# DLRM tower: interaction products staged bank by bank and transposed through memory, with a 5-step linear stage

**Profiler page.** How to read it: one execution, slowest core, us unless ns; L and a number is a source line. 1 busy time by engine, 2 the same in 40 slices (tenths; PEclk the granted TensorE clock), 3 DMA queues, 4 the chain that set the end, 5 groups by cost and what they waited for, 6 DMA issues and landing times.

```text
span 1165.3 us, 12848 instructions
## 1 busy us (share of the span) xinstructions
PE 680.5 (58%) x3847; PEld 534.5 (46%) x3847; DVE 581.1 (50%) x1124; ACT 481.4 (41%) x1459; POOL 401.6 (34%) x436
## 2 busy tenths in 40 slices
PE   4235446748194671946548383573918548288887
PEld 4123334627073371734527163361716427166764
DVE  4226536538175462735447172562727446188750
ACT  2005524536154352533436162452525436157753
POOL 6736261341606235070431607135070532600000
PEclk9558777959697795977869787796968869789998
DMA  8101010000101000010000101000010000100000
GB/s 310 25 16 20 10 23 8 12 19 6 25 2 21 9 12 19 0 25 5 16 14 5 25 0 24 6 10 19 2 26 1 18 12 7 23 1 1 1 1 1
DMA packets 15585, 22.55 MB, mean 19 GB/s; under 512 B 7461, under 2 KB 8127, under 8 KB 15039
## 3 DMA queue, kind: packets, MB, share of 16 engines
q0 software_dynamic: 13312, 13.66, 6.0%
q1 hardware_dynamic: 2240, 8.50, 2.0%
HBM read 22.12 MB, written 0.01 MB: 19 GB/s over the span
## 4 chain that ended last, share of the span: by engine, by line
PE 35%; another core or an unknown queue 26%; ACT 19%; issue 14%; DVE 6%; SPq 0%; DMA 0%; DVEq 0%; ACTq 0%
ACT zd L898 14%; PE bank_z L697 10%; PE bank_z L685 8%; ACT mixed L922 4%; PE bank_b L656 2%; PE bank_z L759 2%; PE bank_z L646 2%; PE bank_d L748 2%; PE bank_b L732 1%; PE bank_c L656 1%; PE bank_c L732 1%; PE bank_c L733 1%; PE bank_b L733 1%; DVE mixed L402 1%
## 5 line engine op out<-in xcount | busy, mean ns | idle before, releaser
L574 POOL DMA_INDIRECT rows<-in_table,ids x416 | 397.6, 956 | 135.0 <-issue 122.8
L898 ACT COPY zd<-bank_z 32x96 f32<-32x96 f32 (+3 forms) x768 | 194.3, 253 | 281.8 <-remote 167.6
L392 DVE COPY zd<-bank_z 32x96 f32<-32x96 f32 (+3 forms) x384 | 103.0, 268 | 231.0 <-remote 164.5
L646 PE MATMUL bank_z<-ident,rows 128*128 128x128 f32 x208 | 45.3, 348 | 291.6 <-ACT zd L898 222.5
L646 PEld LDWEIGHTS bank_z<-ident,rows 128*128 128x128 f32 x208 | 33.8, 183 | 313.3 <-issue 152.9
L568 POOL TENSOR_TENSOR ids<-ids_all,row_base 128x26 int32<-128x26 int32 x16 | 3.8, 236 | 477.3 <-DVE scaled L472 474.3
L697 PE MATMUL bank_z<-wl,zd 128*128 128x512 f32 x288 | 155.3, 672 | 6.4 <-ACT zd L898 6.4
L685 PE MATMUL bank_z<-r_vec 128*128 128x133 f32 x1024 | 139.4, 296 | 27.6 <-ACT zd L898 16.8
L685 PEld LDWEIGHTS bank_z<-r_vec 128*128 128x128 f32 x1024 | 135.3, 207 | 32.3 <-ACT zd L898 16.8
L906 ACT ACTIVATE y_sq<-y 128x512 f32<-128x512 f32 x128 | 75.2, 625 | 90.5 <-DVE y L414 90.4
L732 PE MATMUL bank_b<-mixed,proj_hi 128*128 128x512 f32 x64 | 47.4, 740 | 89.5 <-DVE y L414 50.8
(11 more groups left out here) (114 smaller groups left out, 1018.4 us busy)
## 6 DMA issues: line engine op xcount, KB each, us to landing
rows<-in_table,ids POOLq DMA_INDIRECT x416
wl<-in_wl SPq DMA_DIRECT2D x1, 2304.0 KB
dense_t<-in_dense_t SPq DMA_DIRECT2D x1, 2048.0 KB
w<-in_w SPq DMA_DIRECT2D x1, 1280.0 KB
wsi_b<-in_wsi_b SPq DMA_DIRECT2D x1, 1248.0 KB
w<-in_w SPq DMA_DIRECT2D x1, 512.0 KB
mask_b<-in_mask_b SPq DMA_DIRECT2D x1, 288.0 KB
ids_all<-in_ids SPq DMA_DIRECT2D x1, 208.0 KB, 2.4
```

Of the source, the lines that this page charges most:

```text
L392: ins = v.tensor_copy(to, src)
L574: nc.gpsimd.indirect_dma_start(rows[par][:, c, D * blk:D * (blk + 1)], None, io["table"], bass.IndirectOffsetOnAxis(ap=ids[par][:, n:n + 1 ...
L646: mm = pe.transpose(bank_t[g % 2][:, n * P:(n + 1) * P], rows[par][:, c, :], ident[:])
L898: ins = nc.scalar.copy(to, src)
```

**Old kernel.**

| | before |
|---|---|
| median of 3 runs | 1177.59 us |
| profiled execution | 1167.13 us, span 1165.3 us |
| PE busy | 680.5 us (58%) |
| DVE busy | 581.1 us (50%) |
| ACT busy | 481.4 us (41%) |
| POOL busy | 401.6 us (34%) |
| mean granted TensorE clock | 0.801 of full |
| chain that ended last | PE 35%, another core or an unknown queue 26%, ACT 19%, issue 14%, DVE 6% |
| of it by line | copies to `zd` on ACT 14%, linear matmuls 10%, interaction matmuls 8% |

**Task.**

```python
# B=2048 rows, 26 tables gathered into e: (B, 26, 64); E=128, PROJ=32, MAXD=512, 33*32/2 = 528 pairs
x = layer_norm(dense_t @ Wd.T, gd, bd)                          # (B, 128)
y = layer_norm(einsum('bnd,ed->bne', e, Ws), gs, bs)
y = layer_norm(einsum('bne,pn->bep', y, Wsi), gsi, bsi)
y = swapaxes(y, 1, 2)                                           # (B, 32, 128)
T = concatenate([x[:, None, :], y], axis=1)                     # (B, 33, 128)
Z = einsum('bnd,bmd->bnm', T, T)
Zflat = Z[:, TRIL_I, TRIL_J]                                    # the 528 products below the diagonal
z = layer_norm(Zflat @ Wl.T, gl, bl) * (arange(512) < 384)
h = relu(concatenate([z, dense], 1) @ W_top1 + b_top1)
h = relu(h @ W_top2 + b_top2)
return h @ W_top3
```

**Modification.** The interaction's columns are put in another order (ones, x, the 32 y, one column of padding: 35 items by 4 samples, 140 columns), so that every PSUM bank is copied whole, all 128 partitions in one copy, into a staging tile `zs`. ScalarE takes two banks of a batch and VectorE two: 12 copies per tile in place of 72. SyncE then writes `zs` to device memory with 4 DMAs, one per sample of the quad, waits for them, and reads 7 blocks of products back into `zd` with 7 DMAs, each block at its own partitions. A block holds 5 items and only the rows that the triangle needs, so the linear stage takes 5 steps in place of 9. The linear matmuls wait for these loads, and they stand at other places in PE's order; the samples of a tile are dealt to quads by a stride of 32, through the order of the ids on the host.

```diff
-ZCOLS = OTHERS + QUAD * PROJ
-STEPS = QPK + 1
+ONE, X, Y0 = 0, 1, 2
+STEPS = 5
+BLOCKS = 7
+ITEMS = BLOCKS * STEPS
+ZCOLS = QUAD * ITEMS
+PLACES = [(0, 0), (33, 4), (65, 8), (97, 14), (115, 19), (89, 24), (61, 29)]
...
-        def z_moves(batch):
...
+        def z_bank(batch, n):
+            quads = ZBATCH[batch]
+            first = sum(ZBATCH[:batch]) * ZBANKS + n * quads
+            src = bank_z[:, n, 0:quads * ZCOLS].rearrange("p (g k i j) -> p j k g i", g=quads, k=BLOCKS, j=QUAD)
+            return zs[:, :, :, first:first + quads, :], src
+
+        zx = nc.dram_tensor("zx", (QUAD, PROJ, BLOCKS, QUADS, STEPS), F32, kind="Internal").ap()
...
                 def keep_z(batch):
...
-                    for to, src in z_moves(batch)[1]:
-                        ins = v.tensor_copy(to, src)
+                    for n in (2, 3):
+                        ins = v.tensor_copy(*z_bank(batch, n))
                     ins.then_inc(z_kept_dve, 1)
...
+            sp.wait_ge(prep, prep_at["zd"])
+            for t in range(TILES):
+                sp.wait_ge(z_kept_act, 3 * (t + 1))
+                sp.wait_ge(z_kept_dve, 3 * (t + 1))
+                if t:
+                    sp.wait_ge(z_moved, Z_MOVES * t)
+                for j in range(QUAD):
+                    sp.dma_start(zx[j], zs[j:P:QUAD, j, :, :, :]).then_inc(z_out, 16)
+                sp.wait_ge(z_out, Z_OUT * (t + 1))
+                if t:
+                    sp.wait_ge(l_done, t)
+                for k, (_, lowest) in enumerate(PLACES):
+                    row, n = block_rows(k)
+                    sp.dma_start(zd[row:row + n, :, :].rearrange("r (j g) i -> r j (g i)", j=QUAD),
+                                 zx[:, lowest:PROJ, k, :, :].rearrange("j p g i -> p j (g i)")).then_inc(z_moved, 16)
...
                     if steps[0] == 0:
                         z_banks_free(3)
+                        pe.wait_ge(z_moved, Z_MOVES * t)
...
-                        mm = pe.matmul(bank_l, zd[:, s, :], wl[:, s, :], start=(s == 0), stop=(s == STEPS - 1))
+                        mm = pe.matmul(bank_l, zd[:, :, s], wl[:, s, :], start=(s == 0), stop=(s == STEPS - 1))
...
                 if more:
                     turn(t + 1, 1 - par, 0)
-                if inter:
-                    linear(range(0, 1))
                 if load:
                     project(2)
                 if more:
                     turn(t + 1, 1 - par, 1)
+                if inter:
+                    linear(range(0, 1))
+                if load:
+                    project(3)
                 if inter:
                     linear(range(1, 3))
-                if inter:
-                    linear(range(3, 4))
-                if load:
-                    project(3)
-                if inter:
-                    linear(range(4, 5))
                 if more:
                     turn(t + 1, 1 - par, 2)
-                if inter:
-                    linear(range(5, 7))
                 if inter:
-                    linear(range(7, STEPS))
+                    linear(range(3, STEPS))
...
-                    for to, src in z_moves(batch)[0]:
-                        ins = nc.scalar.copy(to, src)
+                    for n in (0, 1):
+                        ins = nc.scalar.copy(*z_bank(batch, n))
                     ins.then_inc(z_kept_act, 1)
```

More of the change, by code:

```diff
@@ L47 @@
 QUAD = 4
-OTHERS = QUAD + 1
-ZCOLS = OTHERS + QUAD * PROJ
+ONE, X, Y0 = 0, 1, 2
+STEPS = 5
+BLOCKS = 7
+ITEMS = BLOCKS * STEPS
+PAD = Y0 + PROJ
+ZCOLS = QUAD * ITEMS
 QUADS = TILE // QUAD
-QPK = PROJ // 4
-STEPS = QPK + 1
+PLACES = [(0, 0), (33, 4), (65, 8), (97, 14), (115, 19), (89, 24), (61, 29)]
+SUM_X_ROW, CONST_ROW = 32, 64
 Y_PART = [0, 1, 2, 0]
@@ L55 @@
 ZBATCH = [3, 3, 2]
-ZDVE = [1, 2, 1]
-ZDVE_TILE = sum(n > 0 for n in ZDVE)
+Z_MOVES = len(PLACES) * 16
+Z_OUT = 4 * 16
 COLS = [("gd", 1), ("bd", 1), ("gsi_p", 1), ("bsi_p", 1), ("gsi_q", STEPS), ("bsi_q", STEPS), ("gl", 3), ("bl", 3),
@@ L79, in chunk_windows, with block_rows @@
     return out, at
+def block_rows(k):
+    return PLACES[k][0], PROJ - PLACES[k][1]
 def last_batch(j):
@@ L155, in tower @@
         y_r = sb("y_r", [P, MIX_BANKS, 2 * SPB])
-        r_vec = sb("r_vec", [P, QUADS, ZCOLS])
-        zd = sb("zd", [P, STEPS, TILE])
+        r_vec = sb("r_vec", [P, QUADS, ITEMS, QUAD])
+        zs = sb("zs", [P, QUAD, BLOCKS, QUADS, STEPS])
+        zd = sb("zd", [P, TILE, STEPS])
         l_sq = sb("l_sq", [P, MAXD])
@@ L209, in tower @@
         z_kept_dve = sem("z_kept_dve")
+        z_moved = sem("z_moved")
+        z_out = sem("z_out")
         sumx_placed = sem("sumx_placed")
@@ L324, in _ @@
                                  m.rearrange("p (w o) -> p w o", o=1).broadcast_to([P, WIN_COLS, PROJ]), ALU.add))
-            step(v.memset(r_vec[:, :, QUAD:OTHERS], 1.0))
-            step(v.memset(zd[:, STEPS - 1, :], 0.0))
-            step(v.memset(zd[64:65, STEPS - 1, :], 1.0))
+            step(v.memset(r_vec[:, :, ONE:X, :], 1.0))
+            step(v.memset(r_vec[:, :, PAD:ITEMS, :], 0.0))
+            step(v.memset(zd[:], 0.0))
+            step(v.memset(zd[CONST_ROW:CONST_ROW + 1, :, 0:1], 1.0), "zd")
             def scale_x(j):
@@ L363, in last_step_weights @@
                 dve.wait_ge(fold_done, 1)
[L364 to L369, removed]
+                last = wl[:, 0, :]
+                step(v.tensor_scalar(last, last, col["gsi_q"][:, 0:1], None, ALU.mult))
+                step(v.tensor_scalar(wl[0:PROJ, 0, :], bank_l[0:PROJ, :], col["gsi_p"][0:PROJ, :], None, ALU.mult))
+                for row in (SUM_X_ROW, CONST_ROW):
+                    step(v.tensor_copy(wl[row:row + 1, 0, :], bank_l[row:row + 1, :]))
+                step(v.tensor_reduce(means[:, 0:1], last, AX_X, ALU.add))
             def top_weights():
@@ L379, in linear_means @@
             def linear_means():
-                dve.wait_ge(wl_scaled, QPK)
+                dve.wait_ge(wl_scaled, STEPS - 1)
                 step(v.tensor_scalar(means[:, 0:STEPS], means[:, 0:STEPS], -1.0 / MAXD, None, ALU.mult), "wl_means")
@@ L385, in keep_z @@
                 def keep_z(batch):
-                    if not ZDVE[batch]:
-                        return
                     dve.wait_ge(z_done, 3 * (t - 1) + batch + 1)
                     if batch == 0 and top:
-                        dve.wait_ge(l_done, t - 1)
-                    for to, src in z_moves(batch)[1]:
-                        ins = v.tensor_copy(to, src)
+                        dve.wait_ge(z_out, Z_OUT * (t - 1))
+                    for n in (2, 3):
+                        ins = v.tensor_copy(*z_bank(batch, n))
                     ins.then_inc(z_kept_dve, 1)
@@ L438, in y_scale @@
                         ins = v.tensor_tensor(
-                            r_vec[:, quad:quad + SPB // QUAD, OTHERS:ZCOLS].rearrange("e g (s p) -> e g s p", p=PROJ),
+                            r_vec[:, quad:quad + SPB // QUAD, Y0:PAD, :].rearrange("e g p s -> e g s p"),
                             y[:, Y_PART[j], blk, :].rearrange("e (g s p) -> e g s p", g=SPB // QUAD, p=PROJ),
@@ L662, in z_banks_free @@
                     pe.wait_ge(z_kept_act, 3 * (t - 1) + batches)
-                    if any(ZDVE[:batches]):
-                        pe.wait_ge(z_kept_dve, ZDVE_TILE * (t - 1) + sum(n > 0 for n in ZDVE[:batches]))
+                    pe.wait_ge(z_kept_dve, 3 * (t - 1) + batches)
                 def interact(batch):
@@ L685, in interact @@
                         mm = pe.matmul(bank_z[:, n // per_bank, (n % per_bank) * ZCOLS:(n % per_bank + 1) * ZCOLS],
-                                       r_vec[:, first + n, OTHERS:ZCOLS], r_vec[:, first + n, :], start=True, stop=True)
+                                       r_vec[:, first + n, Y0:PAD, :].rearrange("e p s -> e (p s)"),
+                                       r_vec[:, first + n, :, :].rearrange("e i s -> e (i s)"), start=True, stop=True)
                     mm.then_inc(z_done, 1)
@@ L786, in tile_work @@
                     fold(range(0, 1))
-                    fold(range(1, 6))
+                    fold(range(1, 3))
                 if load:
@@ L802, in tile_work @@
                 if load and not inter:
-                    fold(range(6, STEPS))
+                    fold(range(3, STEPS))
                 if load:
@@ L820, in tile_work @@
                     turn(t + 1, 1 - par, 1)
-                if inter:
-                    linear(range(1, 3))
                 if load and not inter:
@@ L829, in tile_work @@
                 if inter:
-                    linear(range(4, 5))
+                    linear(range(1, 3))
                 if more:
                     turn(t + 1, 1 - par, 2)
-                if inter:
-                    linear(range(5, 7))
                 if load and not inter:
@@ L873, in keep_sum_x @@
                 act.wait_ge(sum_x_done, j + 1)
-                nc.scalar.copy(sum_x[PROJ:PROJ + 1, j * BANK:(j + 1) * BANK], bank_w[PROJ:PROJ + 1, :])\
```

(48 more changed lines are left out.)

**Forecast.** The prediction put ScalarE's wait during the gathers, the copies and the linear stage on a tile's path: 8 + 4.3 + 10 - 11, about 11 us less a tile, some 170 us over 15 tiles, from 1167 to 1000 us, range 890 to 1130.

**After the run.** The kernel now needs 6.2% less time.

| | before | after |
|---|---|---|
| median | 1177.97 us (10 runs) | 1107.1 us (10 runs) |
| ratio to before, 95% interval | | 0.9375 [0.9328, 0.9421] |
| profiled span | 1165.3 us | 1105.1 us |
| mean granted TensorE clock | 0.801 | 0.764 |
| ACT busy / DVE busy / PE busy | 481.4 / 581.1 / 680.5 us | 323.3 / 561.9 / 629.9 us |

The account below looks back on a forecast made before the run.

Parts of the forecast that it names:

- half of the 19.84 us: ScalarE's wait ahead of the third batch's copies, during the gathers: fewer instructions would remove 10 us a tile.
- instructions that arrive late: Inferred reading of ScalarE's 19.84 us wait: instructions reach ScalarE and VectorE late while GpSimd's gathers run.
- Copies, 8 us forecast: ScalarE's batch copies, 5.06 us, become two of about 1.0 us together; over three batches 8 us less a tile.
- Linear stage, 4.3 us forecast: Linear matmuls, 9.7 us a tile: five of nine steps leave 5.4, so 4.3 us less.
- The trip through memory, 11 us forecast as a cost: Two DMA phases in series, out and back, 6 us each, 12 together; 11 us a tile count as added.
- The way to the slower side: DMAs held during gathers, about 20 us a phase, wait stays: 26 us more a tile, near 1550 us; slower, chance 0.14.

**Why the prediction was right in direction and wrong in size.**

The main cause of the outcome: in both kernels the other engines do little for as long as GpSimd issues a tile's 26 gathers, and the change shortened only what runs outside that stretch. The stretch took 33.27 us of a 69.22 us tile before and 33.21 us of a 64.54 us tile after; in one such stretch of the changed kernel ScalarE was busy for 5.4 us, VectorE for 7.6 and PE for 11.6. With 13 gathers instead of 26 it took 17.0 us in both kernels, each stretch outside it stayed within 0.8 us, and the kernels took 261 us (changed) and 236 us (before) less. So about half of the tile could not be had by copying less.

The step that failed is "With 12 copies for 72 the engines need fewer instructions during the gathers, and I let half of the 19.84 us go: 10 us", of a wait of ScalarE ahead of copies. It rested on reading the wait as instructions that arrive late. ScalarE's instructions fell from 1459 to 775, and a wait of 19.84 us ahead of copies became one of 23.74 us ahead of a cast. The 10 us a tile of that term came to 0.06. The wait had not belonged to the copies in the first place: in five of ten tiles of the kernel before, the copies waited for 4.6 to 12.3 us only and a later cast for 7.6 to 17.5, and the stretch was as long. What the traces show against late instructions: ScalarE and VectorE leave the wait ahead of the copies of a tile's third and last interaction batch at the same hundredth of a microsecond (551.64 both; 591.47 both in the kernel before), and there both wait for one signal, from PE's last matmul of the batch. The two instruction queues moved 16 and 15 packets in the whole run, and none from 550 to 621 us of the kernel before, the tile with the 19.84 us. The Trainium skill, page "Runtime: NRT & Kernel Launch", section "Instruction fetch mechanics", says that an engine refills its instructions by itself in 16 KiB blocks and that this is mostly hidden; one of the two queues agrees with the size, 0.26 MB in 16 packets, the other moved 0.12 MB in 15. One remnant stays unexplained: in that tile the last five of ScalarE's 18 copies of the batch, with no wait between them in the program, each came 0.44 to 1.14 us after the one before was over, where the 18 of the first batch, ahead of the gathers, stood end to end.

The other terms, per tile:
- Copies, 8 us forecast. The copies themselves did shrink as reckoned: a batch of 5.06 us on ScalarE to 0.95. But only the first batch stands wholly outside the gathers, and its stretch, from the tile's first interaction batch to the next gathers, shortened by 2.0 us. The third batch, which in five of ten tiles of the kernel before ran on beyond the last gather (in one to 600.03 us, where the last gather's row ended at 596.02), is now through inside the gathers' stretch, with the transposes and a projection behind it.
- Linear stage, 4.3 us forecast. 9 steps became 5, but the matmuls went from 155.3 to 111.4 us, 2.7 us a tile, as one record takes 828 ns for 672. One of the five steps now runs during the gathers (granted clock 0.50 in one tile, from 561.06 on) and two right after a long wait of PE: in another tile it had waited for 18.39 us ahead of the last projection, and the granted clock was 0.56 over the first four records behind it (3.25 us), so mostly at the lower of its two levels, 1.2 GHz, and 1.00, the full 2.4 GHz, over the next four (1.99 us). In a tile of the kernel before, the clock was 0.50 around the first step, 0.91 over the next three and 1.00 over the last five. The new order of `zd` also makes its slices strided, and a weight load takes 316 ns for 190 (medians); but the shortest matmul records take 592 ns for 590, so at full clock the stride does not show in them.
- Where the steps stand. Before, four of the nine steps stood ahead of the last projection and five behind it; now it is one, inside the gathers' stretch, and four. The way from the last gather to the last projection lost 4.1 us (9.81 to 5.70), to the copies and to the linear stage together. No run parts them, but the five tiles of the kernel before whose third batch was through before the last gather took 7.4 us for it, the other five 12.3. The stretch behind it, from the last projection to the next first interaction batch, even grew by 1.5 us, with one step fewer. The sum over the four stretches is the gain in the traces: 2.0 + 4.1 - 1.5 + 0.06, or 4.7 us a tile, where 11 had been forecast. On the chip where the changed kernel was run again the gain was 52.7 us, 3.3 us for each of 16 tiles.
- Left out of the sum: the new column order makes VectorE write `r_vec` with a stride, 1095 ns for 688. With the order of the input put back in that write alone the kernel took 1066.1 us beside 1088.9, so this cost 22.8 us, 1.4 us a tile.
- The trip through memory, 11 us forecast as a cost. With the 11 DMAs and their waits taken out the kernel took 1052.1 us, where the changed kernel took 1088.9 on chips on which the kernel before took the same: 37 us, 2.3 us a tile. The phases were sized about right: the stores were issued at 552.51 and the loads at 556.74, 4.2 us later, and the linear stage began at 561.06. But all of that lies before the last gather's end at 576.62, in time in which the engines would mostly have stood anyway. The Trainium skill, page "DMA: Bandwidth & Descriptors", section "Anatomy of one DMA", fits a transfer on the GpSimd path at about 2.0 us and its bytes at 436 GB/s, an estimate of 3.3 us for the 573 KB of stores taken as one transfer; these went by SyncE's queue, while gathers ran, and the measured 4.2 us are what counts.

Two errors went against each other: 10 us of gain and 9 us of cost, both in the gathers' stretch, were put on the path and were not there. That they nearly cancel is luck. What is left is the copies and the linear stage: with the trip's 2.3 us and the write's 1.4 added back to the 3.3 us a tile of that chip, they brought some 7 of their 12.3 us, an estimate that takes the parts as adding up. The way to the slower side that the prediction named, DMAs held as the copies were, didn't come about: the stretch stayed as long and the trip cost 2.3 us.

**What to carry to other kernels.**

A wait that the profile can put down to no instruction has to be tied to something before a part of it is booked as gain: see what runs beside it in several tiles (here half of them showed it ahead of another instruction) and when it ends, and take it as fixed until a run that changes just that has moved it. Work moved into a stretch that is held by something else is cheap (here a fifth of its forecast cost), and work saved in it can be worth next to nothing, so the stretches are priced one by one. And a new layout is priced at its writers too: here the saved copies paid for a strided write of another engine.

**What was not expected of the hardware.**

While GpSimd issues indirect gathers, one in 1.25 us, what other engines await from PE seems to reach them late. In a tile of the changed kernel, ahead of the gathers, PE's first interaction batch ended at 536.21 and its readers began at 536.32 and 536.34. During them, the third batch began at 546.52 and took 2.07 us, and its readers on both engines began at 551.64; the mixing matmuls of 549.36 were over at 550.67, and their reader, free since 552.33, began at 576.07. The other way there was no such delay: PE's transposes at 552.60 followed ScalarE's and VectorE's copies, over at 552.33 and 552.45. With half the gathers the reader of the mixing matmuls began 2.8 us after the last gather's row, and its wait was 12.38 us for 23.74. That the signals of PE are what comes late is read from these times; how the gathers do it stays open, and neither gathers of fewer bytes nor other ways of issuing them were tried.
